# A conditional mixing and low-rank adapter kernel: all products of the loop in 128x32 column tiles

## The chip, the cores and the metric

The kernel runs on one core of a Trainium2 chip. The metric is the time of one execution on the device in microseconds (us), lower is better. A core has five engines that run their own instruction streams and meet at semaphores: TensorE (PE, with its weight loads as PEld), VectorE (DVE), ScalarE (ACT), GpSimd (POOL) and SyncE (SP), which issues the DMAs here.

## The reference

For each of 64 batch elements the input is a 128 x 2048 matrix x[b] (channels by positions). Its mixing matrix (one of 16) and its adapter (one of 8) are chosen by index:

```python
def _L0_cond_ref(x, condition, weights):
    W = weights[condition]                     # (64, 128, 128)
    return jnp.einsum('bct,bcd->bdt', x, W)
...
    B_sel = B[adapter_ids]                     # (64, 16, 2048)
    A_sel = A[adapter_ids]                     # (64, 2048, 16)
    Bx = jnp.einsum('bni,bri->bnr', x, B_sel)
    out = jnp.einsum('bnr,bor->bno', Bx, A_sel)
    return out * SCALING                       # SCALING = 1
x = x + _L0_cond_ref(x, itok_B_0_15, L0_cond_weights)
x = x + _L1_cond_ref(x, L1_cond_A, L1_cond_B, itok_B_3_7)
```

So y = (I + W)^T x, v = y B^T with rank 16, and the output is y + v A^T, all in fp32.

## The kernel before, in words

The 2048 positions of an element are 16 chunks of 128. PE computes y transposed, with positions on the partitions. All four products of a batch element b are matmuls with a stationary operand (loaded first) and a moving operand of 128 columns:

- mix (L297): for each chunk, the stationary operand is 128 columns of x_sb and the moving one w_sel, which POOL has made as W + I (L229). Four chunks are a group and fill one PSUM bank of y_ps; ACT copies each group to y_sb (L422) and counts it in the semaphore y_kept. There are four groups g = 0 to 3 in an element and three banks.
- down (L310): for each chunk, 16 columns of b_sel are stationary and y_sb moves. The chunks of a row of four go to the four column tiles of the array (tile_position (0, 32 t)), so that tile t sums the chunks 4q + t in the partitions from 32 t. DVE copies the four partial sums to part_sb (L495).
- total (L318): one product with the constant matrix spread adds the four partial sums and repeats the result in eight blocks of 16 partitions.
- DVE splits it into bf16 terms (L500 to L508), v_terms.
- up (L322): for each chunk, 128 columns of a_sel (bf16 terms of A, picked by DVE, L516) are stationary and v_terms moves. DVE adds y_sb and up_ps (L521), and SP stores the result.

The order of PE is written out by hand. In step b of the loop (a round of Fori has four steps) it is:

```python
mix(b, k, 0, landed)
down(b - 1, (k - 1) % SLOTS)
up(b - 2, (k - 2) % SLOTS)
mix(b, k, 1)
total(b - 1)
mix(b, k, 2)
mix(b, k, 3)
```

Ahead of the loop stand the products of the first four elements and the transposes of A by PE (turn, L351), behind it two ups, a down and a total. SP issues the load of x for b + 6 when mix(b + 2) is done (L172), and the store of b when DVE has added it (L186); both go through queue q1. The code of PE itself comes through queue q8.

Of the kernel before, what the change touches and what calls it, by code (L numbers as in the profile page):

```python
# [40 lines left out]
def cond_mix_adapter_kernel(nc, x, condition, adapter, mix_w, up_a, down_b, out):  # L41
# [4 lines left out]
    S, D = mix_w.shape[1:]  # L46
    P, ADAPTERS, CHUNKS, R = up_a.shape
    TILES = 4
    Q = P // TILES
# [12 lines left out]
    bank_of = [n % Y_BANKS for n in range(SLOTS * GROUPS)]  # L62
    bank_of[-1] = 1

    def bank_user_before(n):

        m = n - 1
        while bank_of[m % len(bank_of)] != bank_of[n]:
            m -= 1
        return n - m  # L70

    def banks_before(b):

        return WHOLE + (b - WHOLE) * GROUPS

    def wait(engine, sem, value):

        if not isinstance(value, int) or value > 0:
            engine.wait_ge(sem, value)

    with ExitStack() as ctx:
        def sb(name, shape, dt=F32):
            return ctx.enter_context(nc.sbuf_tensor(name, shape, dt))

        def sem(name):
            return ctx.enter_context(nc.semaphore(name))

        x_sb = [sb(f"x_sb{s}", [C, T]) for s in range(SLOTS)]
# [13 lines left out]
        w_sel = [sb(f"w_sel{s}", [C, D]) for s in range(2)]  # L102
        b_sel = [sb(f"b_sel{s}", [P, CHUNKS * R]) for s in range(2)]
        a_sel = [sb(f"a_sel{s}", [P, T], BF16) for s in range(2)]
        ident = sb("ident", [P, P])
        ident_bf = sb("ident_bf", [P, P], BF16)
        spread = sb("spread", [P, TERMS, R])
        minus_v1 = sb("minus_v1", [P, 1])
        minus_v2 = sb("minus_v2", [P, 1])
        part_sb = sb("part_sb", [P, D])  # L110
# [3 lines left out]
        v_terms = [sb(f"v_terms{s}", [P, D], BF16) for s in range(2)]  # L114

        y_ps = [ctx.enter_context(nc.psum_tensor(f"y_ps{i}", [P, BANK], F32)) for i in range(Y_BANKS)]
        up_ps = ctx.enter_context(nc.psum_tensor("up_ps", [P, CHUNKS * D], F32))
        v_ps = ctx.enter_context(nc.psum_tensor("v_ps", [P, BANK], F32))

        part_cols, v_cols = v_ps[:, 0:D], v_ps[:, D:2 * D]  # L120
# [34 lines left out]
        v_made = sem("v_made")  # L155
# [127 lines left out]

        FILLED = 5 + TERMS

        @block.tensor
        def _(pe):
            def mix(b, k, g, landed=None):

                n = k * GROUPS + g  # L290
                if g == 0:
                    pe.wait_ge(w_ready, b + 1)
                    pe.wait_ge(x_loaded[k], landed)
                wait(pe, y_kept, GROUPS * b + g - bank_user_before(n) + 1)
                for j in range(4):
                    c = 4 * g + j
                    last = nc.tensor.matmul(y_ps[bank_of[n]][:, j * D:(j + 1) * D],  # L297
                                            x_sb[k][:, c * P:(c + 1) * P], w_sel[k % 2][:, :],
                                            start=True, stop=True)
                last.then_inc(y_made, 1)  # L300

            def down(b, k):

                pe.wait_ge(y_kept, GROUPS * (b + 1))
                pe.wait_ge(b_ready, b + 1)
                wait(pe, v_step, 3 * b - 1)
                for q in range(CHUNKS // TILES):
                    for t in range(TILES):
                        c = q * TILES + t
                        last = nc.tensor.matmul(part_cols[Q * t:Q * t + R, :], b_sel[k % 2][:, c * R:(c + 1) * R],  # L310
                                                y_sb[k][:, c * D:(c + 1) * D], start=(q == 0),
                                                stop=(q == CHUNKS // TILES - 1), tile_position=(0, Q * t))
                last.then_inc(part_made, 1)

            def total(b):

                pe.wait_ge(part_kept, b + 1)
                nc.tensor.matmul(v_cols, spread[:, :, :].rearrange("p j r -> p (j r)"), part_sb[:, :],  # L318
                                 start=True, stop=True).then_inc(v_made, 1)

            def up_chunk(k, c):
                return nc.tensor.matmul(up_ps[:, c * D:(c + 1) * D], a_sel[k % 2][:, c * P:(c + 1) * P],  # L322
                                        v_terms[k % 2][:, :], start=True, stop=True)

            def up(b, k, picks=None):
                pe.wait_ge(v_split, b + 1)
                pe.wait_ge(a_ready, b if picks is None else picks)
                wait(pe, z_done, b)
                for c in range(CHUNKS):
                    last = up_chunk(k, c)  # L330
                last.then_inc(up_made, 1)

            def up_by_bank(b, k):
                pe.wait_ge(v_split, b + 1)
                pe.wait_ge(a_ready, b)
                pe.wait_ge(z_done, banks_before(b))
                for g in range(GROUPS):
                    for c in range(4 * g, 4 * g + 4):
                        last = up_chunk(k, c)
                    last.then_inc(up_made, 1)  # L340

            def turn(a):

                if a % (ADAPTERS // PARTS) == 0:
                    part = a // (ADAPTERS // PARTS)
                    pe.wait_ge(terms_dve, part + 1)
                    pe.wait_ge(terms_act, part + 1)
                wait(pe, stacked_dve, a - 1)
                wait(pe, stacked_act, a - 1)
                for c in range(CHUNKS):  # L350
                    last = nc.tensor.transpose(  # L351
                        stack_ps[a % 2][:, c * P:(c + 1) * P],
                        a_terms[:, a * CHUNKS + c, :, :].rearrange("p j r -> p (j r)"), ident_bf[:, :])
                last.then_inc(turned, 1)

            def step(b, k, landed):
# [11 lines that stand above are left out]
            pe.wait_ge(built, 4)  # L368
            for b in range(2):
                for g in range(GROUPS):  # L370
                    if (b, g) == (0, EARLY // (4 * P)):
                        pe.wait_ge(x_rest_loaded, 16)
                    mix(b, b, g, 16)
            pe.wait_ge(filled, FILLED)
            pe.wait_ge(part_cleared, 1)
            turn(0)
            turn(1)
            down(0, 0)
            mix(2, 2, 0, 16)
            mix(2, 2, 1)  # L380
            turn(2)
            turn(3)
            total(0)
            mix(2, 2, 2)
            turn(4)
            turn(5)
            mix(2, 2, 3)
            turn(6)
            turn(7)
            down(1, 1)  # L390
            mix(3, 3, 0, 16)
            total(1)
            mix(3, 3, 1)
            pe.wait_ge(stacked_dve, ADAPTERS)
            pe.wait_ge(stacked_act, ADAPTERS)
            up(0, 0, 1)
            down(2, 2)
            mix(3, 3, 2)
            mix(3, 3, 3)
            total(2)  # L400
            pe.wait_ge(a_ready_act, 1)
            up(1, 1, 1)
            with pe.Fori(1, BODIES) as i:
                for k in range(SLOTS):
                    step(i * SLOTS + k, k, i * 16 + 16)
            up_by_bank(N - 2, SLOTS - 2)
            down(N - 1, SLOTS - 1)
            total(N - 1)
            up_by_bank(N - 1, SLOTS - 1)
# [200 lines left out]
```

## Time and profile before

| What | Value |
|---|---|
| Time, median of 3 runs | 407.81 us (404.6 to 408.7) |
| Span of the profiled execution | 404.4 us |
| Lowest of the three times | 404.6 us |
| PE busy, PEld busy | 386.0 us (95%), 363.3 us (90%) |
| DVE, ACT, POOL busy | 300.0, 163.2, 63.3 us |
| DMA | 137.77 MB, mean 341 GB/s |

The span lies next to the lowest of the three times, 3.4 us under their median. Busy time counts an instruction from its start to its modelled end, so that matmuls that overlap are counted once. "L297" is line 297 of the kernel; a group names its output and inputs with the buffer numbers left out. An idle time's "issue" is one for which the profile shows no one that was waited for.

### The profile page before, as it was taken

What the parts mean: (1) busy time and instruction counts of PE and PEld (TensorE: products, weight loads), DVE (VectorE), ACT (ScalarE), POOL (GpSimd) and SP (SyncE); (2) the same over time, 40 slices, a digit from 0 to 9 for tenths busy, and PEclk for the clock granted to TensorE, in tenths of its full rate; (3) what the DMA queues carried; (4) which work ended last, traced back from release to release, by engine and by line L of the source; (5) the groups of instructions that cost most, each with busy time, mean ns of one, the idle gap of its engine ahead of it and who ended that gap; (6) DMA issues with size and microseconds to landing.
All of it is one profiled execution on the core that took longest, in us unless ns stands there. A gap on an engine that the chain in (4) does not pass through costs nothing.

```text
span 404.4 us, 14375 instructions
## 1 busy us (share of the span) xinstructions
PE 386.0 (95%) x5376; PEld 363.3 (90%) x5376; DVE 300.0 (74%) x478; ACT 163.2 (40%) x269; POOL 63.3 (16%) x150
## 2 busy tenths in 40 slices
PE   3899989999999999999999999999999999999992
PEld 3798889999999999999999999999999999999982
DVE  0977777787778777877786777778777877777785
ACT  1675333344334334433443343344334433443440
POOL 1711111111111111111111111111111111111100
PEclk9999999999999999999999999999999999999998
DMA  6984899999999999999999999999999999999837
GB/s 213 421 335 178 307 310 293 370 363 357 370 361 350 340 387 353 348 372 360 361 369 349 355 360 351 362 357 370 378 356 333 350 369 370 359 331 390 356 156 260
DMA packets 20607, 137.77 MB, mean 341 GB/s; under 512 B 2292, under 2 KB 2804, under 8 KB 4340
## 3 DMA queue, kind: packets, MB, share of 16 engines
q1 hardware_dynamic: 20596, 137.64, 94.3%
q8 instruction: 6, 0.10, 0.1%
q14 instruction: 5, 0.04, 0.0%
HBM read 70.52 MB, written 67.11 MB: 340 GB/s over the span
## 4 chain that ended last, share of the span: by engine, by line
PE 89%; DVE 3%; POOL 2%; DMA 2%; issue 1%; SPq 1%; ACT 0%; DVEq 0%; POOLq 0%
PE y_ps L297 55%; PE v_ps L310 15%; PE up_ps L322 15%; PE v_ps L318 4%; DMA w_first<-in_mix_w 1%; POOL spread L266 1%; DVE a_terms L521 1%; PE up_ps L351 1%; DVE a_terms L579 1%; ACT a_stack L433 0%; DVE a_sel L516 0%; DMA cond_sb<-in_condition 0%; SPq L176 0%; DVE v_rest L502 0%; POOLq L233 0%
## 5 line engine op out<-in xcount | busy, mean ns | idle before, releaser
L297 PE MATMUL y_ps<-w_sel,x_sb 128*128 128x128 f32 x2048 | 256.2, 279 | 6.4 <-POOL w_sel L241 6.3
L297 PEld LDWEIGHTS y_ps<-w_sel,x_sb 128*128 128x128 f32 x2048 | 241.6, 194 | 7.2 <-issue 7.0
L422 ACT COPY y_sb<-y_ps 128x512 f32<-128x512 f32 x256 | 150.3, 587 | 222.8 <-PE y_ps L297 222.7
L521 DVE TENSOR_TENSOR a_terms<-y_sb,up_ps 128x2048 f32<-128x2048 f32 x62 | 141.9, 2289 | 50.1 <-PE up_ps L322 50.1
L322 PEld LDWEIGHTS up_ps<-v_terms,a_sel 128*128 128x128 bf16 x1024 | 57.5, 98 | 16.3 <-issue 13.6
L322 PE MATMUL up_ps<-v_terms,a_sel 128*128 128x128 bf16 x1024 | 68.3, 220 | 3.2 <-DVE v_terms L508 2.3
L310 PE MATMUL v_ps<-y_sb,b_sel 128*16 128x128 f32 x2048 | 68.5, 274 | 1.4 <-issue 1.2
L229 POOL TENSOR_TENSOR w_sel<-w_all,ident 128x128 f32<-128x128 f32 x60 | 27.5, 458 | 208.1 <-PE y_ps L297 207.8
L310 PEld LDWEIGHTS v_ps<-y_sb,b_sel 128*16 128x16 f32 x2048 | 50.3, 96 | 9.4 <-issue 1.8
L516 DVE COPY a_sel<-a_stack 128x2048 bf16 x63 | 43.0, 683 | 0.6 <-ACT a_stack L433 0.6
L235 POOL COPY b_sel<-b_all 128x256 f32 x64 | 26.8, 419 | 102.1 <-PE v_ps L310 101.1
L495 DVE COPY part_sb<-v_ps 128x128 f32<-128x128 f32 x63 | 18.4, 291 | 29.6 <-PE v_ps L310 29.4
L508 DVE SCALAR_TENSOR_TENSOR v_terms<-v_second,minus_v,v_rest 128x128 bf16<-128x128 bf16 x64 | 27.2, 425 | 2.3
L318 PE MATMUL v_ps<-part_sb,spread 128*128 128x128 f32 x128 | 25.0, 277 | 0.5 <-ACT part_sb L472 0.4
L502 DVE SCALAR_TENSOR_TENSOR v_rest<-v_first,minus_v,v_ps 128x128 f32<-128x128 bf16 x64 | 22.2, 348 | 2.3
L318 PEld LDWEIGHTS v_ps<-part_sb,spread 128*128 128x128 f32 x128 | 19.4, 192 | 1.0 <-ACT part_sb L472 0.7
L505 DVE CAST v_second<-v_rest 128x128 bf16<-128x128 f32 x64 | 17.2, 269 | 2.2
L500 DVE CAST v_first<-v_ps 128x128 bf16<-128x128 f32 x64 | 18.2, 284 | 0.7 <-PE v_ps L318 0.6
L351 PE MATMUL up_ps<-ident_bf,a_terms 128*128 128x128 bf16 x128 | 7.8, 219 | 1.3 <-POOL spread L266 1.3
L351 PEld LDWEIGHTS up_ps<-ident_bf,a_terms 128*128 128x128 bf16 x128 | 7.4, 98 | 1.5 <-POOL spread L266 1.5
L433 ACT COPY a_stack<-up_ps 128x1024 bf16<-128x1024 bf16 x8 | 7.7, 1016 | 1.8 <-PE up_ps L351 1.8
L480 DVE CAST a_terms<-a_all 128x1024 bf16<-128x1024 f32 x2 | 1.5, 762 | 8.7 <-DMA a_all<-in_up_a 8.7
(29 smaller groups left out, 36.7 us busy)
## 6 DMA issues: line engine op xcount, KB each, us to landing
x_sb<-in_x SPq DMA_DIRECT2D x63, 1024.0 KB, 8.3
out_z<-a_terms SPq DMA_DIRECT2D x62, 1024.0 KB, 10.1
out_z<-a_terms SPq DMA_DIRECT2D x8, 256.0 KB, 3.0
a_all<-in_up_a SPq DMA_DIRECT2D x2, 512.0 KB, 7.0
b_all<-in_down_b SPq DMA_DIRECT2D x1, 1024.0 KB, 10.2
w_all<-in_mix_w SPq DMA_DIRECT2D x1, 1024.0 KB, 14.8
x_sb<-in_x SPq DMA_DIRECT2D x1, 768.0 KB, 4.2
w_first<-in_mix_w SPq DMA_DIRECT2D x4, 64.0 KB, 7.2
```

What stands on the lines that cost most here:

```text
L229: nc.gpsimd.tensor_tensor(w_sel[s][:, :], w_all[:, bass.ds(which * D, D)], ident[:, :], ALU.add).then_inc(w_ready, 1)
L235: nc.gpsimd.tensor_copy(b_sel[s][:, :], b_all[:, bass.ds(which * (CHUNKS * R), CHUNKS * R)]).then_inc(b_ready, 1)
L297: last = nc.tensor.matmul(y_ps[bank_of[n]][:, j * D:(j + 1) * D], x_sb[k][:, c * P:(c + 1) * P], w_sel[k % 2][:, :], start=True, stop=True)
L310: last = nc.tensor.matmul(part_cols[Q * t:Q * t + R, :], b_sel[k % 2][:, c * R:(c + 1) * R], y_sb[k][:, c * D:(c + 1) * D], start=(q == 0) ...
L318: nc.tensor.matmul(v_cols, spread[:, :, :].rearrange("p j r -> p (j r)"), part_sb[:, :], start=True, stop=True).then_inc(v_made, 1)
L322: return nc.tensor.matmul(up_ps[:, c * D:(c + 1) * D], a_sel[k % 2][:, c * P:(c + 1) * P], v_terms[k % 2][:, :], start=True, stop=True)
L351: last = nc.tensor.transpose(stack_ps[a % 2][:, c * P:(c + 1) * P], a_terms[:, a * CHUNKS + c, :, :].rearrange("p j r -> p (j r)"), ident_ ...
L422: nc.scalar.copy(y_sb[k][:, g * BANK:(g + 1) * BANK], y_ps[bank_of[k * GROUPS + g]][:, :]).then_inc(y_kept, 1)
L502: nc.vector.scalar_tensor_tensor(out=v_rest[:, :], in0=v_first[:, :], scalar=minus_v1[:, 0:1], in1=v_cols, op0=ALU.mult, op1=ALU.add).then ...
L508: nc.vector.scalar_tensor_tensor(out=v_terms[s][:, :], in0=v_second[:, :], scalar=minus_v2[:, 0:1], in1=v_rest[:, :], op0=ALU.mult, op1=AL ...
L516: nc.vector.tensor_copy(a_sel[s][:, :], a_flat[:, bass.ds(which * T, T)]).then_inc(a_ready, 1)
L521: nc.vector.tensor_tensor(z_sb[k], y_sb[k][:, :], up_ps[:, :], ALU.add).then_inc(z_done, 1)
```

## The change

Mix, total and up issue four matmuls where they issued one. Each has 32 columns of the same stationary operand, the whole moving operand, and writes 32 partitions of the same output through its own column tile. Down had this form already and is left as it is; so are the transposes of the set-up. All waits, semaphores, buffers and the order of the products stay. The lines shift by up to 8: mix is L300, down L313, total L322 and up L328.

```diff
--- before.py
+++ after.py
@@ -283,6 +283,8 @@
 
         FILLED = 5 + TERMS
 
+        spread_cols = spread[:, :, :].rearrange("p j r -> p (j r)")
+
         @block.tensor
         def _(pe):
             def mix(b, k, g, landed=None):
@@ -294,9 +296,10 @@
                 wait(pe, y_kept, GROUPS * b + g - bank_user_before(n) + 1)
                 for j in range(4):
                     c = 4 * g + j
-                    last = nc.tensor.matmul(y_ps[bank_of[n]][:, j * D:(j + 1) * D],
-                                            x_sb[k][:, c * P:(c + 1) * P], w_sel[k % 2][:, :],
-                                            start=True, stop=True)
+                    for t in range(TILES):
+                        last = nc.tensor.matmul(y_ps[bank_of[n]][Q * t:Q * (t + 1), j * D:(j + 1) * D],
+                                                x_sb[k][:, c * P + Q * t:c * P + Q * (t + 1)], w_sel[k % 2][:, :],
+                                                start=True, stop=True, tile_position=(0, Q * t))
                 last.then_inc(y_made, 1)
 
             def down(b, k):
@@ -315,12 +318,17 @@
             def total(b):
 
                 pe.wait_ge(part_kept, b + 1)
-                nc.tensor.matmul(v_cols, spread[:, :, :].rearrange("p j r -> p (j r)"), part_sb[:, :],
-                                 start=True, stop=True).then_inc(v_made, 1)
+                for t in range(TILES):
+                    last = nc.tensor.matmul(v_cols[Q * t:Q * (t + 1), :], spread_cols[:, Q * t:Q * (t + 1)],
+                                            part_sb[:, :], start=True, stop=True, tile_position=(0, Q * t))
+                last.then_inc(v_made, 1)
 
             def up_chunk(k, c):
-                return nc.tensor.matmul(up_ps[:, c * D:(c + 1) * D], a_sel[k % 2][:, c * P:(c + 1) * P],
-                                        v_terms[k % 2][:, :], start=True, stop=True)
+                for t in range(TILES):
+                    last = nc.tensor.matmul(up_ps[Q * t:Q * (t + 1), c * D:(c + 1) * D],
+                                            a_sel[k % 2][:, c * P + Q * t:c * P + Q * (t + 1)],
+                                            v_terms[k % 2][:, :], start=True, stop=True, tile_position=(0, Q * t))
+                return last
 
             def up(b, k, picks=None):
                 pe.wait_ge(v_split, b + 1)
```

On PE, the start of a round of the loop reads so before (mix group 0, down, up, mix group 1):

```order
L79 ISA [waits x_loaded0]
L297 MATMUL y_ps<-w_sel,x_sb 128x128 [waits y_kept]
L297 MATMUL y_ps<-w_sel,x_sb 128x128 x3
L79 ISA [waits b_ready,y_kept]
L310 MATMUL v_ps<-y_sb,b_sel 16x128 [waits v_step]
L310 MATMUL v_ps<-y_sb,b_sel 16x128 x15
L327 REGISTER_ALU [waits v_split]
L322 MATMUL up_ps<-v_terms,a_sel 128x128 [waits z_done,a_ready]
L322 MATMUL up_ps<-v_terms,a_sel 128x128 x15
L297 MATMUL y_ps<-w_sel,x_sb 128x128 [waits y_kept]
L297 MATMUL y_ps<-w_sel,x_sb 128x128 x3
```

After the change the same place is:

```order
L79 ISA [waits x_loaded0]
L300 MATMUL y_ps<-w_sel,x_sb 32x128 [waits y_kept]
L300 MATMUL y_ps<-w_sel,x_sb 32x128 x15
L79 ISA [waits b_ready,y_kept]
L313 MATMUL v_ps<-y_sb,b_sel 16x128 [waits v_step]
L313 MATMUL v_ps<-y_sb,b_sel 16x128 x15
L335 REGISTER_ALU [waits v_split]
L328 MATMUL up_ps<-v_terms,a_sel 32x128 [waits z_done,a_ready]
L328 MATMUL up_ps<-v_terms,a_sel 32x128 x63
L300 MATMUL y_ps<-w_sel,x_sb 32x128 [waits y_kept]
L300 MATMUL y_ps<-w_sel,x_sb 32x128 x15
```

The waits stand at the same products; between two of them there are 16 matmuls in place of 4 (mix), 64 in place of 16 (up) and, just behind these rows, 4 in place of 1 (total).

## Rows read from the trace of the kernel before

**Rows 1.** The page: head, busy shares, and what the DMAs moved in 40 slices.

```profile
span 404.4 us, 14375 instructions
...
PE 386.0 (95%) x5376; PEld 363.3 (90%) x5376; DVE 300.0 (74%) x478; ACT 163.2 (40%) x269; POOL 63.3 (16%) x150
...
GB/s 213 421 335 178 307 310 293 370 363 357 370 361 350 340 387 353 348 372 360 361 369 349 355 360 351 362 357 370 378 356 333 350 369 370 359 331 390 356 156 260
```

**Rows 2.** The page: the chain that ended last, share of the span by engine.

```profile
PE 89%; DVE 3%; POOL 2%; DMA 2%; issue 1%; SPq 1%; ACT 0%; DVEq 0%; POOLq 0%
```

**Rows 3.** The page: the costliest groups.

```profile
L297 PE MATMUL y_ps<-w_sel,x_sb 128*128 128x128 f32 x2048 | 256.2, 279 | 6.4 <-POOL w_sel L241 6.3
L297 PEld LDWEIGHTS y_ps<-w_sel,x_sb 128*128 128x128 f32 x2048 | 241.6, 194 | 7.2 <-issue 7.0
L422 ACT COPY y_sb<-y_ps 128x512 f32<-128x512 f32 x256 | 150.3, 587 | 222.8 <-PE y_ps L297 222.7
...
L310 PE MATMUL v_ps<-y_sb,b_sel 128*16 128x128 f32 x2048 | 68.5, 274 | 1.4 <-issue 1.2
...
L310 PEld LDWEIGHTS v_ps<-y_sb,b_sel 128*16 128x16 f32 x2048 | 50.3, 96 | 9.4 <-issue 1.8
```

**Rows 4.** Timeline of one step: start, length, engine, instructions [idle before, releaser].

```profile
199.69 0.59 ACT L422 COPY y_sb<-y_ps 128x512 f32<-128x512 f32 x1 [0.31 <-PE y_ps L297]
...
199.83 0.46 POOL L229 TENSOR_TENSOR w_sel<-w_all,ident 128x128 f32<-128x128 f32 x1 [3.54 <-PE y_ps L297]
...
200.47 1.07 PE L310 MATMUL v_ps<-y_sb,b_sel 128*16 128x128 f32 x32
...
201.47 1.07 PE L322 MATMUL up_ps<-v_terms,a_sel 128*128 128x128 bf16 x16
...
202.38 1.11 PE L297 MATMUL y_ps<-w_sel,x_sb 128*128 128x128 f32 x8
202.65 2.29 DVE L521 TENSOR_TENSOR a_terms<-y_sb,up_ps 128x2048 f32<-128x2048 f32 x1 [0.75 <-PE up_ps L322]
...
203.55 2.84 PE L297 MATMUL y_ps<-w_sel,x_sb 128*128 128x128 f32 x24
...
205.68 0.46 POOL L229 TENSOR_TENSOR w_sel<-w_all,ident 128x128 f32<-128x128 f32 x1 [3.54 <-PE y_ps L297]
```

**Rows 5.** Timeline of PE alone, from 199.4 us on.

```profile
199.15 1.39 PE L297 MATMUL y_ps<-w_sel,x_sb 128*128 128x128 f32 x11
```

**Rows 6.** Windows in one down: matmuls of L310 under way (x), clock, DMA share, GB/s.

```profile
200.50:200.59 0.09, 0.09 (x4) 1.00 1.08 455
200.62:200.70 0.08, 0.08 (x8) 1.00 0.49 205
200.73:200.81 0.08, 0.08 (x12) 1.00 1.69 717
```

**Rows 7.** Who waited for whom: total us, times, longest.

```profile
PEld up_ps L322 <- issue: 13.6, 60, 1.1
```

**Rows 8.** Windows of 50 us: length, busy PE, PEld, DVE, ACT, POOL (x), clock, DMA share, GB/s.

```profile
100.00:150.00 50.00, 50.00 (x717) 47.01 (x716) 37.55 (x61) 19.96 (x34) 7.69 (x18) 1.00 1.00 362
```

**Rows 9.** DMA issues from 100 to 110 us, and from 350 to 360 us.

```profile
x_sb<-in_x SPq DMA_DIRECT2D x2, 1024.0 KB, 8.5
...
x_sb<-in_x SPq DMA_DIRECT2D x2, 1024.0 KB, 8.6
```

**Rows 10.** The page: DMA queues by kind, packets, MB, share.

```profile
q8 instruction: 6, 0.10, 0.1%
```

**Rows 11.** The same queue from 0 to 95 us.

```profile
q8 instruction: 6, 0.10, 0.4%
```

**Rows 12.** The same queue from 52 to 54 us.

```profile
q8 instruction: 1, 0.02, 3.5%
```

**Rows 13.** Timeline from 54.0 to 55.2 us, in the loop's first round.

```profile
54.89 0.49 PE L310 MATMUL v_ps<-y_sb,b_sel 128*16 128x128 f32 x9 [1.21 <-issue]
54.89 0.20 PEld L310 LDWEIGHTS v_ps<-y_sb,b_sel 128*16 128x16 f32 x8 [1.49 <-issue]
```

## The prediction

> **What bounds the kernel now.** Read the shares first: TensorE (PE) is busy 95% of the span, and in the chain that ended last it holds 89% [rows 1, 2]. Then the costliest groups: mixing waits 6.4 us in all, for the first weights, and down 1.4 us, while ACT stands idle 222.8 us until PE has made y [rows 3]. So the length of the loop is the length of PE's own instruction stream: 5.85 us for one batch element, from one selection of w_sel to the next [rows 4], and 60 such steps are the loop.
>
> What PE does in a step stands in its timeline [rows 4, 5]. An fp32 product of 128x128x128 shows as two passes (2048 records for 1024 products [rows 3]), and passes that follow each other start (2.84 - 0.275) / 23 = 0.1115 us apart (0.275 us is one pass, start to end, the 279 ns of the group with its slow start left out). The bf16 products of up start (0.91 us from 201.47 to 202.38) / 16 = 0.057 us apart. The product down is already in four column tiles: 32 passes in 1.00 us. The close-up shows how: 4 passes are under way until 200.59, 8 from 200.62, 12 from 200.73, all at a granted clock of 1.00 [rows 6]. They start in fours, one for each tile, and the fours follow about 0.11 us apart, as single passes of full width do. Four column tiles thus stream side by side, and four tiled matmuls take the time of one full one, although each carries only its own columns. That is the row on which the whole change rests.
>
> **The change, part by part.** *Mixing and total.* 32 and 2 passes a step become 34 fours of passes. At 0.11 us a four (8 fours fit between 0.105 and (1.07 - 0.28) / 7 = 0.113) this is 34 x (0.1115 - 0.11) = 0.05 us less, with ends of +0.05 and -0.2. What differs from down is the weight load: 32 columns a tile, where down loads 16. A load record is 194 ns for 128 columns and 96 ns for 16 [rows 3], 0.87 ns a column, so 14 ns more a tile; the next load runs beside the matmuls, and 32 columns (28 ns) are well inside 110 ns, if the tiles load side by side. If they load one after the other, 4 x 28 = 112 ns just fills the four: about nothing again, at worst 4 x 14 = 56 ns a four, +1.9 us a step.
>
> *Up.* 16 bf16 matmuls become 64. Nothing in the trace is bf16 and tiled. Lower bound: fours at 0.057 us, as the full ones, change 0. Upper bound: PE can't start matmuls faster than it does in down, 1.00 us / 32 = 0.031 us with its switch or 0.0275 us without: 64 x 0.0275 = 1.76 us in place of 0.91, +0.85 us a step. I take the lower one: inside a four of down, the four matmuls start within 0.03 us [rows 6], so 0.0275 us is the wait for the stream and not the engine's pace. The Trainium skill speaks against it: TensorE: Matmul & The Clock Gate, Part 1, gives about 25 ns as the least distance between two matmul starts. As an estimate from that page up would take 64 x 25 ns = 1.6 us, which is the third rival below. Down's starts inside a four lie closer than the rule has it; down's mean, 27.5 ns, agrees with it.
>
> *Change of mode.* Down stands between full-width work on both sides. From its first start to the first of up are 1.00 us, eight fours are 0.88: 0.12 us for leaving the tiles, and the engine names no wait for it: "issue", 13.6 us over 60 steps, 0.23 us each [rows 4, 7]. Entering: the last mixing pass starts at 199.15 + 1.39 - 0.275 = 200.265, down at 200.47; 0.205 less 0.11 are 0.095 us [rows 5]. After up, the first full fp32 load costs another 1.11 - 0.275 - 7 x 0.1115 = 0.055 us. With everything in one mode, leaving (0.12) and the fp32 load (0.055) go. Of entering I give back only 0.03, between 0 and 0.095: down also waits for the last copy of y, which ends at 199.69 + 0.59 = 200.28, 0.19 us before down starts [rows 4], and this wait takes the place of the switch. TensorEngine Tiling (Array Packing) of the Trainium skill says under Key Properties that a change of the tiling mode drains the engine; by that rule alone the full 0.095 us would come back, and the forecast would be 4 us lower.
>
> The sum for a step is 0.05 + 0.12 + 0.055 + 0.03 = 0.255 us, and over the 60 steps of the loop and what stands of a step around it (61) it is 15.6 us, say 16. The set-up gains nothing: its transposes stay full, so that it has two more switches (0.2 us), beside waits.
>
> *Who is next?* DVE is busy 37.55 us in 50 [rows 8], 4.4 us a step of 5.6: no bound. Its sum waits for up and up for its sum; 2.29 us are done 2.3 us before the next up. The DMA queues are the nearest: their share is 1.00 at 362 GB/s, and 2.1 MB in 5.59 us would be 375 GB/s. But loads land 8.5 us after issue near 100 us as near 350 us [rows 9], so no backlog builds up; packets of a slice came at up to 421 GB/s [rows 1]. I count nothing and keep this as a rival.
>
> *Code.* The instructions of PE in a step, loads and matmuls, rise from 2 x (32 + 2 + 32 + 16) = 164 to 2 x (128 + 8 + 32 + 64) = 464, those of a round of four steps from 656 to 1856. The whole text of PE has 128 products of mixing, 128 of down and 8 of total with two passes each, and 128 of up and 128 transposes with one, each with its load: 2 x 784 = 1568 instructions now. PE's instruction queue q8 brought 6 packets of 16 KB for it, all before 95 us [rows 10, 11]; a part was there at the start, so one packet is about 250 instructions. A round is then 43 KB now and 121 KB after. How late code looks stands in the first round: in the middle of down, where no wait is, both halves of PE stood still for 1.2 and 1.49 us with "issue" as cause, after a packet had come between 52 and 54 us [rows 12, 13]. That was for a packet that PE uses up in 250 / 164 x 5.85 = 8.9 us; afterwards it uses one up in 250 / 464 x 5.6 = 3.0 us. The change adds 128 x 12 + 8 x 12 + 128 x 6 = 2400 instructions, some ten packets for the first pass. At 1.49 us each that is 15 us, hidden it is 0. As only one of the six shows such a gap, and as a PE that stands still sends no new loads that could be in the way, I take 5 us.
>
> The total is 404.4 - 16 + 5 = 393 us of span. The span shown is that of an execution at the low end of the times (404.6 is the lowest); the median of the three runs lies 3.4 us above it. So the forecast is **397 us**, and its own range 390 to 403.
>
> **Rivals.** *First: the round no longer stays on the chip.* 43 KB stay: after 95 us, with eleven rounds to go, no code is fetched [rows 10, 11]. Whether 121 KB do, no row says. If not, each of the 15 rounds fetches some 8 packets again, beside a data queue at a share of 1.00. The price is that of the one late packet, 1.49 us, less what is covered: 0.5 to 1.5 us, so 60 to 180 us, and the time 450 to 570 us; where only the return to the round's start misses, 15 x 1.5 to 3 us, 420 to 440 us. It decides from the point at which less code is held than a round has. Chance 0.27. Advanced Engine Details and Errata of the Trainium skill, ISA Cache, gives TensorE 128 KB in lines of 16 KB; by that a round of 121 KB fits, with no line to spare, and this rival falls.
>
> *Second: the DMA queues become the bound.* Against it are the steady landings; for it the share of 1.00. The step stays at 5.8 us: 404 to 408 us. Chance 0.10.
>
> *Third: PE can't issue bf16 tiles at 0.014 us each.* Then up takes 1.76 us, +0.85 us a step, +52 us: 397 + 52 = 449 us. Chance 0.10. With it goes the case of tiles that load one after another in mixing, up to +116 us, 0.02.
>
> *Fourth: the first pass of code costs as much as the modes give back,* 15 us in place of 5: 407 us, chance 0.06. That the change doesn't do what it says can be left out: the order shows every product in 32-column pieces but down, which had them.
>
> **The numbers.** 397 us with 0.45 for its case. A measurement of this kernel tells about 1% from no change, so 403.7 and 411.9 us are the bounds. Faster: the forecast's case and a little of the second, 0.47. Same: most of the second and the fourth, 0.14. Slower: code that is fetched again, 0.27, slow issue or loads, 0.12: 0.39. The range reaches from 386 (full 0.095 for entering, no late code) to 470: above that lie the worse half of the first rival and serial loads.
>
> **What would show it.** A step of about 5.59 us between two selections of w_sel; the "issue" of up's loads gone from 13.6 us to near 0; up's 64 matmuls in 0.9 us (step right) or 1.7 (third rival); mixing passes in fours 0.11 us apart; q8 at some 16 packets (forecast) or over 100 (first rival), and PE idle with "issue" inside the loop's rounds. The forecast is wrong if q8 goes on after the first round, or if PE begins to wait for x_sb.

## The result, and the profile after

The changed kernel takes **722.23 us** (median of 4 runs, 713.06 to 749.49), the kernel before 406.79 us beside it (404.6 to 408.7, 4 runs). The ratio is 1.764, 95% interval 1.751 to 1.776: it is slower by 76%. The ratio and its interval compare fast runs alone (713.06 and 719.65 us of the changed kernel; its two longer runs count as slow), which is why it is a little under the ratio of the medians. The prediction said 397 us and a range that ended at 470.

The page after is that of the shortest execution, 713.06 us. Its head, busy time, clock, code queue, chain and costliest group:

```profile
span 711.3 us, 33575 instructions
...
PE 471.4 (66%) x14976; PEld 436.0 (61%) x14976; DVE 297.7 (42%) x478; ACT 163.4 (23%) x269; POOL 65.8 (9%) x150
...
PEclk9998798888988987888798887977889889788898
...
q8 instruction: 141, 2.31, 1.4%
...
PE 64%; issue 31%; POOL 2%; DVE 1%; DMA 1%; SPq 0%; ACT 0%; POOLq 0%; DVEq 0%
...
L300 PE MATMUL y_ps<-w_sel,x_sb 128*32 128x128 f32 x8192 | 322.8, 309 | 194.1 <-issue 187.6
```

Against [rows 1, 2], PE went from 95% to 66% of the span and from 89% to 64% of the chain, where 31% are now "issue": time in which the engine waited for nothing that the profile shows. Mixing alone idles 194.1 us, where [rows 3] have 6.4. The granted clock (PEclk, tenths of full speed in 40 slices) moves between 7 and 9, with a mean of 0.844. Before, it was 9 in all slices but the last:

```profile
PEclk9999999999999999999999999999999999999998
```

And q8, which brought 6 packets [rows 10], brought 141. Of them, 124 came behind 95 us, where before there was none [rows 11]. The queue from 95 to 710 us:

```profile
q8 instruction: 124, 2.03, 1.4%
```

Who waited for whom (total us, times, longest), PE's part:

```profile
PE y_ps L300 <- issue: 187.6, 62, 6.5
...
PE up_ps L328 <- issue: 34.5, 26, 4.4
```

These are 222 us in which PE stood still. One such gap in the timeline of PE (start, length, instructions, idle time before):

```profile
299.75 1.47 PE L300 MATMUL y_ps<-w_sel,x_sb 128*32 128x128 f32 x43
307.30 1.94 PE L300 MATMUL y_ps<-w_sel,x_sb 128*32 128x128 f32 x32 [6.07 <-issue]
309.00 1.94 PE L313 MATMUL v_ps<-y_sb,b_sel 128*16 128x128 f32 x32
310.71 0.88 PE L328 MATMUL up_ps<-v_terms,a_sel 128*32 128x128 bf16 x25
313.51 0.74 PE L328 MATMUL up_ps<-v_terms,a_sel 128*32 128x128 bf16 x39 [1.92 <-issue]
```

The last matmul before the first gap starts at 299.75 + 1.47 - 0.27 = 300.95, the next at 307.30. Both belong to mixing, and the profile names no engine that was waited for. The 32 passes behind the gap and the down behind them are the first group of a step, here the first of a round: the trace has the jump back to the round's start at 300.44 us. The second gap stands in the middle of up, after 25 of its 64 matmuls, where the program has no wait at all. In the windows (length, busy PE, PEld, DVE, ACT, POOL, clock, DMA share, GB/s) the engine does nothing and then goes on at a clock of 0.50:

```profile
302.00:307.20 5.20, 0.00 (x0) 0.00 (x0) 0.61 (x2) 0.00 (x0) 0.00 (x0) 0.75 0.90 277
307.30:309.00 1.70, 1.70 (x32) 1.60 (x36) 0.00 (x0) 0.00 (x0) 0.00 (x0) 0.50 0.96 371
```

At the half clock the 32 passes of a mixing group, eight fours, lie between 307.30 and 309.00: 0.21 us a four in place of 0.11. Code packets in the first gap, from 302.5 to 305 us:

```profile
q8 instruction: 2, 0.03, 6.4%
```

Counted over the whole trace, the gaps stand at fixed places of PE's text. In each of the 14 later rounds there is one where the round begins, 2.2 to 6.5 us long, 68 us in all. All others of over 0.6 us in these rounds stand a multiple of 256 instructions apart: at 1985, 2241, 2497, 2754, 3010 and 3522 of those that the trace records, to within one. So a packet of 16 KB holds 256 instructions.

Where no packet is late, the step is what was forecast. Two selections of w_sel in the same kernel (timeline of POOL):

```profile
117.14 0.46 POOL L229 TENSOR_TENSOR w_sel<-w_all,ident 128x128 f32<-128x128 f32 x1 [10.80 <-PE y_ps L300]
...
122.72 0.46 POOL L229 TENSOR_TENSOR w_sel<-w_all,ident 128x128 f32<-128x128 f32 x1 [3.35 <-PE y_ps L300]
```

122.72 - 117.14 = 5.58 us, against 5.85 in [rows 4] and the 5.59 of the prediction. So the tiles did what they should, in ten of the loop's 59 distances between selections (5.58 to 5.69 us); the others were stretched by code.

### The profile page after: what moved, and what is told of

It is laid out like the page before. It is cut to its first block, busy times and chain, and to the rows that moved or that the text cites. A ratio compares the mean times of both kernels' runs of the same rounds, so it can differ in the third digit from the quotient of the medians.

```text
span 711.3 us, 33575 instructions
## 1 busy us (share of the span) xinstructions
PE 471.4 (66%) x14976; PEld 436.0 (61%) x14976; DVE 297.7 (42%) x478; ACT 163.4 (23%) x269; POOL 65.8 (9%) x150
## 4 chain that ended last, share of the span: by engine, by line
PE 64%; issue 31%; POOL 2%; DVE 1%; DMA 1%; SPq 0%; ACT 0%; POOLq 0%; DVEq 0%
PE y_ps L300 40%; PE v_ps L313 10%; PE up_ps L328 10%; PE v_ps L322 3%; PE up_ps L359 1%; POOL w_sel L229 1%; POOL spread L266 1%; DMA w_first<-in_mix_w 1%; DVE a_terms L529 0%; ACT a_stack L441 0%; DVE a_terms L587 0%; DMA cond_sb<-in_condition 0%; SPq L176 0%; POOL w_sel L241 0%; DVE v_rest L510 0%
## 5 line engine op out<-in xcount | busy, mean ns | idle before, releaser
L300 PE MATMUL y_ps<-w_sel,x_sb 128*32 128x128 f32 x8192 | 322.8, 309 | 194.1 <-issue 187.6
L300 PEld LDWEIGHTS y_ps<-w_sel,x_sb 128*32 128x32 f32 x8192 | 279.9, 126 | 212.2 <-issue 211.1
L328 PE MATMUL up_ps<-v_terms,a_sel 128*32 128x128 bf16 x4096 | 89.0, 234 | 36.8 <-issue 34.5
L328 PEld LDWEIGHTS up_ps<-v_terms,a_sel 128*32 128x32 bf16 x4096 | 79.1, 104 | 44.0 <-issue 41.4
L313 PE MATMUL v_ps<-y_sb,b_sel 128*16 128x128 f32 x2048 | 92.4, 323 | 0.6 <-issue 0.6
L313 PEld LDWEIGHTS v_ps<-y_sb,b_sel 128*16 128x16 f32 x2048 | 72.3, 115 | 9.0 <-issue 5.5
L229 POOL TENSOR_TENSOR w_sel<-w_all,ident 128x128 f32<-128x128 f32 x60 | 30.9, 515 | 359.2 <-PE y_ps L300 358.9
L322 PE MATMUL v_ps<-part_sb,spread 128*32 128x128 f32 x512 | 35.9, 320 | 0.7 <-DVE part_sb L503 0.4
L322 PEld LDWEIGHTS v_ps<-part_sb,spread 128*32 128x32 f32 x512 | 23.4, 131 | 1.4 <-DVE part_sb L503 0.6
L533 DVE COPY a_stack<-up_ps 128x1024 bf16<-128x1024 bf16 x8 | 5.4, 688 | 6.7 <-PE up_ps L359 6.7
```

The lines of the kernel that those rows point to most:

```text
L229: nc.gpsimd.tensor_tensor(w_sel[s][:, :], w_all[:, bass.ds(which * D, D)], ident[:, :], ALU.add).then_inc(w_ready, 1)
L300: last = nc.tensor.matmul(y_ps[bank_of[n]][Q * t:Q * (t + 1), j * D:(j + 1) * D], x_sb[k][:, c * P + Q * t:c * P + Q * (t + 1)], w_sel[k % ...
L322: last = nc.tensor.matmul(v_cols[Q * t:Q * (t + 1), :], spread_cols[:, Q * t:Q * (t + 1)], part_sb[:, :], start=True, stop=True, tile_posi ...
L328: last = nc.tensor.matmul(up_ps[Q * t:Q * (t + 1), c * D:(c + 1) * D], a_sel[k % 2][:, c * P + Q * t:c * P + Q * (t + 1)], v_terms[k % 2][ ...
```

## The experiments

Ten kernels ran. "Theory A" is that the lost time is code: the text of a round no longer stays where PE fetches it from. "Theory B" is that the tiles, the fourfold number of instructions or the clock are slow by themselves.

**round12.** PE's round written out for 12 steps instead of 4; the same matmuls of full width are executed.

```diff
-            with pe.Fori(1, BODIES) as i:
-                for k in range(SLOTS):
-                    step(i * SLOTS + k, k, i * 16 + 16)
+            with pe.Fori(0, 5) as i:
+                for k in range(12):
+                    step(i * 12 + (SLOTS + k), k % SLOTS, i * 48 + (32 + 16 * (k // SLOTS)))
```

> The kernel before with one thing changed: PE's round in the loop is written out for 12 steps in place of 4 (5 rounds in place of 15). PE executes the same matmuls in the same order, all of full width but down; only the text grows: a round is about 129 KB in place of 43 KB. Theory A (the slowdown of the change is code that no longer stays on the chip and is fetched in every round): the instruction queue q8 brings some 9 packets in each of 5 rounds, about 50 in all, in place of 6. Since PE uses up a packet in about 8.9 us here (3.0 us in the changed kernel), fewer of them come late: 408 to 450 us. Theory B (column tiles themselves are slow in long streams, or the clock falls because of them, and code is no cause): time as before, 404 to 409 us, no gaps, whatever q8 shows.

Measured: 444.67 us, ratio 1.092 (1.084 to 1.100), as theory A had it. Head and q8 of its page, then its waits:

```profile
span 442.8 us, 14345 instructions
...
q8 instruction: 51, 0.84, 0.7%
```

```profile
PE y_ps L297 <- issue: 21.4, 5, 5.1
...
PE v_ps L310 <- issue: 5.1, 8, 1.2
```

Without one tiled instruction more, a longer text alone brings the same picture: q8 with 51 packets, and 26.5 us of PE in gaps. Theory B has no place for this. Most packets are hidden here, since PE takes 8.9 us for the code of one. Four of the five gaps in mixing stand at the four jumps back to the round's start, 5.0 to 5.1 us each; the longest in down, 1.2 us, stand at the instruction where the late packet of the kernel before stood. The gaps are 26.5 of the 39 us lost; the rest was not taken apart. From one jump to the next the trace has 10, 10, 10 and 11 packets.

**round8.** The same for 8 steps, 86 KB.

```diff
+            with pe.Fori(0, 7) as i:
+                for k in range(8):
+                    step(i * 8 + (SLOTS + k), k % SLOTS, i * 32 + (32 + 16 * (k // SLOTS)))
+            for b in range(60, 64):
+                step(b, b % SLOTS, 16 * (b // SLOTS) + 16)
```

> The kernel before with PE's round written out for 8 steps (7 rounds and 4 steps behind them): about 86 KB a round, again the same matmuls. Theory A with a store of 128 KB: the round stays, q8 brings each part once, 12 packets, 404 to 412 us. Theory A with a store of 64 KB: q8 brings 6 packets a round, about 45, and late ones cost 0 to 30 us. Theory B: as before, 404 to 409 us.

Measured: 405.59 us, ratio 1.000 (0.997 to 1.003).

```profile
q8 instruction: 11, 0.18, 0.2%
```

11 packets: a round of 86 KB stays. A store of 64 KB is out.

**mix_tiled** and **up_tiled.** The changed kernel with up, and with mixing, put back to full width.

```diff
 # mix_tiled
-                for t in range(TILES):
-                    last = nc.tensor.matmul(up_ps[Q * t:Q * (t + 1), c * D:(c + 1) * D],
...
+                return nc.tensor.matmul(up_ps[:, c * D:(c + 1) * D], a_sel[k % 2][:, c * P:(c + 1) * P],
 # up_tiled
-                    for t in range(TILES):
-                        last = nc.tensor.matmul(y_ps[bank_of[n]][Q * t:Q * (t + 1), j * D:(j + 1) * D],
...
+                    last = nc.tensor.matmul(y_ps[bank_of[n]][:, j * D:(j + 1) * D],
```

> The changed kernel with up put back to full width: mixing and total are tiled (down was). A round is about 94 KB, a packet of code is used up in about 3.9 us. Theory A with a store of 128 KB: q8 about 13 packets, no gaps in the loop; the entry into down no longer changes the mode but up does on both sides, so the step is 5.75 to 5.85 us and the time 400 to 410 us. Theory A with less room: q8 near 100 packets and 500 to 640 us. Theory B (tiled mixing is slow by itself): gaps or slow passes with few packets on q8, and most of the change's 307 us, as mixing holds two thirds of the tiled work.

> The changed kernel with mixing put back to full width: up and total are tiled (down was). A round is about 70 KB. Theory A with a store of 128 KB: q8 about 10 packets; down and up share a mode, then mixing changes it, so the step stays within 0.1 us of 5.85: 402 to 412 us. Theory A with 64 KB: q8 about 80 packets, 430 to 560 us. Theory B: bf16 tiles slow by themselves, up's 64 matmuls in over 1.5 us, 440 us or more.

Measured: mix_tiled 418.24 us, ratio 1.032 (1.029 to 1.035); up_tiled 431.79 us, ratio 1.067 (1.063 to 1.071). Both lie above what theory A with a store of 128 KB had said, though neither fetches its round again. First mix_tiled: q8 of its page, and two rows of PE's timeline.

```profile
q8 instruction: 12, 0.20, 0.2%
```

```profile
68.86 0.93 PE L300 MATMUL y_ps<-w_sel,x_sb 128*32 128x128 f32 x25 [1.56 <-issue]
...
76.82 4.70 PE L300 MATMUL y_ps<-w_sel,x_sb 128*32 128x128 f32 x82 [3.40 <-issue]
```

Two selections of w_sel of mix_tiled, far from the start:

```profile
302.88 0.46 POOL L229 TENSOR_TENSOR w_sel<-w_all,ident 128x128 f32<-128x128 f32 x1 [3.60 <-PE y_ps L300]
...
308.71 0.46 POOL L229 TENSOR_TENSOR w_sel<-w_all,ident 128x128 f32<-128x128 f32 x1 [3.60 <-PE y_ps L300]
```

Its step is 5.83 us, inside the expectation; the 13 us over the kernel before (15 in the profiled execution, spans of 419.2 and 404.4 us) are paid in the first pass through the code: among others gaps of 1.56 and 3.40 us before 77 us, and the half clock behind the second one (82 passes in 4.70 us). From 87 us on all distances between selections are 5.82 to 5.84 us. Late code of a first pass was expected in the prediction, at 5 us; here it is nearly three times that.

Then up_tiled, whose q8 brought 9 packets: four rows of one step.

```profile
202.73 1.01 PEld L327 LDWEIGHTS up_ps<-v_terms,a_sel 128*32 128x32 bf16 x64
202.84 1.08 PE L327 MATMUL up_ps<-v_terms,a_sel 128*32 128x128 bf16 x64
...
204.93 0.43 PE L321 MATMUL v_ps<-part_sb,spread 128*32 128x128 f32 x8
...
205.29 1.64 PEld L299 LDWEIGHTS y_ps<-w_sel,x_sb 128*128 128x128 f32 x14 [0.20 <-issue]
```

Up's 64 bf16 matmuls start within 1.08 - 0.22 = 0.86 us, so theory B is wrong for up. What my expectation left out is total: it was tiled between two mixing groups of full width, so that this kernel changes the mode four times a step, not twice. The idle 0.20 us before 205.29 is such a change. The selections give a step of 6.21 us, 0.36 more than before, and 60 x 0.36 = 22 us are most of the 26. That total's two changes are the cause of the 0.36 is argued from the order of the products; no run had total alone put back to full width.

**slots3_full, slots3_tiled, slots3_all_tiled.** To keep the tiles and shrink the round, x, y and z got three slots (and the selected weights three buffers), so that a round has three steps. In slots3_tiled only the loop is tiled, in slots3_all_tiled everything is.

```diff
-    SLOTS = 4
+    SLOTS = 3
+    FIRST = 4
...
-    bank_of[-1] = 1
...
+            form[0] = True     # slots3_full: False
+            with pe.Fori(0, ROUNDS) as i:
+                for j in range(SLOTS):
+                    k = FIRST + j
+                    step(i * SLOTS + k, k % SLOTS, i * 16 + 16 * (k // SLOTS + 1))
+            form[0] = False    # slots3_all_tiled: True
```

> The kernel before, with three slots for x, y, z (and three buffers for the selected weights) in place of four, so that the loop is 20 rounds of three steps. All products of full width but down. It is the control for the next two. PE's round is 32.5 KB of code. Both theories: step 5.85 us, 403 to 410 us; if three slots are too few for loads that take 8.3 us, PE waits for x_sb and it is slower, which the next two then share.

> The same with the loop's products in column tiles, as the change has them, and the set-up and the last two elements of full width. A step executes the same 464 loads and matmuls as in the changed kernel, but the round of three steps is 89 KB of code, not 118 KB. Theory A (the time went into code that is fetched again in every round): q8 some 10 packets, step 5.58 us as in the undisturbed steps of the changed kernel, and 16 us less than slots3_full in the loop, of which the first pass through the round gives back 5 to 15 us: 388 to 402 us. Theory B (4 times as many instructions are slow by themselves, or the clock falls from them): step well over 5.85 us and 500 us or more.

> The same with the set-up and the last elements tiled as well: all products as in the changed kernel, the text 3578 instructions. Theory A: as slots3_tiled plus the late packets of the longer set-up, 5 more packets, 3 to 15 us more: 395 to 415 us. Theory B: 500 us or more.

Measured, ratios to the kernel before: slots3_full 408.01 us, 1.006 (1.002 to 1.010); slots3_tiled **399.03 us**, 0.985 (0.982 to 0.989); slots3_all_tiled 407.29 us, 1.004 (1.002 to 1.007). Pages in this order:

```profile
span 404.1 us, 14456 instructions
...
q8 instruction: 5, 0.08, 0.1%
```

```profile
span 397.7 us, 32456 instructions
...
PE 373.3 (94%) x14376; PEld 357.4 (90%) x14376; DVE 297.8 (75%) x478; ACT 162.6 (41%) x269; POOL 64.3 (16%) x150
...
q8 instruction: 9, 0.15, 0.2%
```

```profile
span 405.6 us, 33656 instructions
...
PE 375.5 (93%) x14976; PEld 358.1 (88%) x14976; DVE 297.7 (73%) x478; ACT 163.0 (40%) x269; POOL 64.6 (16%) x150
...
q8 instruction: 14, 0.23, 0.2%
```

slots3_all_tiled executes the same 14976 loads and 14976 matmuls as the changed kernel and takes 407 us in place of 722. What differs is a round of 89 KB in place of 118 KB, with 14 packets in place of 141, and the three slots, which alone leave the time where it was (slots3_full). Theory B is out. PE is busy 375.5 us in it and 471.4 in the changed kernel, 96 us more. In the changed kernel's trace 170 us of PE's busy time lie at the half clock, which is about 85 us lost, against 7 us in slots3_all_tiled (3 lost): the half clock is about 82 of the 96. slots3_tiled is 1.5% faster than the kernel before, the only run of this case that gains. One of its steps:

```profile
199.59 2.87 PE L306 MATMUL y_ps<-w_sel,x_sb 128*32 128x128 f32 x96
...
201.73 0.46 POOL L229 TENSOR_TENSOR w_sel<-w_all,ident 128x128 f32<-128x128 f32 x1 [3.35 <-PE y_ps L306]
...
202.32 1.07 PE L319 MATMUL v_ps<-y_sb,b_sel 128*16 128x128 f32 x32
...
203.20 1.08 PE L339 MATMUL up_ps<-v_terms,a_sel 128*32 128x128 bf16 x64
...
204.09 1.06 PE L306 MATMUL y_ps<-w_sel,x_sb 128*32 128x128 f32 x32
```

It shows each term of the prediction. Between down (202.32) and up (203.20) lie 0.88 us, eight fours, where [rows 4] have 1.00: leaving the tiles costs nothing now. Up takes 0.89 us. Mixing behind it starts without its slow first load. The last pass of mixing starts at 199.59 + 2.87 - 0.275 = 202.185, down 0.135 us later, 0.025 more than a four; before it was 0.095 more. The next selection of w_sel is 5.60 us on (most of the others 5.58 or 5.59):

```profile
207.33 0.52 POOL L229 TENSOR_TENSOR w_sel<-w_all,ident 128x128 f32<-128x128 f32 x1 [3.35 <-PE y_ps L306]
```

The DMA queues follow: a window of 250 us of the loop (columns as in [rows 8]) has 375 GB/s where the one of before had 362, and PE busy throughout.

```profile
100.00:350.00 250.00, 250.00 (x10403) 241.25 (x10396) 196.68 (x315) 105.11 (x179) 39.62 (x90) 1.00 1.00 375
```

**after_few_bytes.** The changed kernel with an eighth of the bytes on q1; most of x is not loaded and most of the output is left out.

```diff
+                    sp.dma_start(x_sb[slot][:, :FEW], x[b, :, :FEW]).then_inc(x_loaded[slot], 16)
...
-                sp.dma_start(out[b, :, :], z_sb[slot]).then_inc(z_stored[slot], 16)
+                sp.dma_start(out[b, :, :FEW], z_sb[slot][:, :FEW]).then_inc(z_stored[slot], 16)
```

> The changed kernel, with an eighth of the data on the queue: from element 6 on a load brings only 256 of the 2048 columns of x, and a store writes only 256, the rest is left out. PE's instructions are the same. Theory A1 (code is fetched again each round, and a packet is late because it stands among the loads and stores of q1): q8 still 141 packets, but the gaps shrink to under 1 us each and the time to 400 to 480 us. Theory A2 (a fetch is slow by itself, 3 us and more from request to use): q8 141 packets and 650 to 720 us.

Measured: 546.56 us, ratio 1.354 (1.345 to 1.364), between the two.

```profile
PE 415.9 (76%) x14976; PEld 383.8 (71%) x14976; DVE 299.3 (55%) x478; ACT 163.2 (30%) x269; POOL 65.1 (12%) x150
...
q8 instruction: 141, 2.31, 1.9%
```

```profile
PE y_ps L304 <- issue: 98.5, 66, 3.5
...
PE up_ps L332 <- issue: 12.7, 15, 1.0
```

The same 141 packets, but 111 us of gaps in place of 222, and 416 us of PE busy in place of 471. So about half of the stall is that code stands among loads and stores, and half is there with q1 at 15.6% of the DMA engines' time as well. Neither A1 nor A2 alone is right. The trace says where the second half stands: 46 of the 111 us are 14 gaps at the jumps back to the round's start, 3.0 to 3.5 us each, though the packets are as short as elsewhere (about 1 us); nearly all the rest stands where one part of the text ends and the next begins. Between two jumps there are 9 packets each time. Why the jump costs more than the other places, no run tells.

**up7_at_813 and up7_at_1701.** Is the limit one of bytes? The same round of 105 KB, begun at two places of the text.

```diff
+                if not form[0] or c >= 7:
+                    return nc.tensor.matmul(up_ps[:, c * D:(c + 1) * D], a_sel[k % 2][:, c * P:(c + 1) * P],
...
+            form = [False]     # up7_at_1701: [True]
...
+            form[0] = True
             with pe.Fori(1, BODIES) as i:
```

> Rounds of four steps as in the changed kernel; in the loop mixing, down, total and 7 of the 16 chunks of up are tiled, the other 9 chunks are of full width; the set-up and the last elements are of full width. The round is 1676 instructions, 105 KB, and begins at instruction 813 of PE's text. If code comes in parts of 256 instructions, whose borders stand where the late packet of the kernel before puts one (instruction 1227), the round lies in 7 such parts. Theory A (a round that touches 8 parts is fetched again each time, one of 7 is not): q8 about 12 packets, 400 to 425 us. A plain limit in bytes between 94 and 118 KB says the same of this kernel and the next, whichever way it falls.

> The very same round of 105 KB, but the set-up and the last elements have the loop's forms, so that the round begins at instruction 1701 and touches 8 parts instead of 7. Theory A: q8 over 100 packets (15 rounds of 8) and 500 to 700 us. A plain limit in bytes: as up7_at_813, with some 4 more packets for the longer set-up and 3 to 15 us for them.

Measured: up7_at_813 419.91 us, ratio 1.031 (1.026 to 1.036); up7_at_1701 733.64 us, 1.807 (1.797 to 1.816), more than theory A's 500 to 700 us, as its price of a late packet was again too low.

```profile
span 418.5 us, 29231 instructions
...
q8 instruction: 10, 0.16, 0.2%
```

```profile
span 731.0 us, 30119 instructions
...
q8 instruction: 140, 2.29, 1.3%
```

Instruction for instruction the same round, and 314 us between the two. Only the set-up differs in form: other than was expected, the last elements are tiled in both, as the edit leaves the form on behind the loop. slots3_tiled and slots3_all_tiled, which differ in the set-up too, lie 8 us apart. It is not the bytes but the number of parts of 256 instructions that the round touches: with the border that the late packet of the kernel before gives (instruction 1227), the rounds of 3, 4, 5, 6 and 7 parts stayed (slots3_full, before, up_tiled, round8 and the two tiled slots3 kernels, mix_tiled and up7_at_813) and those of 8 and 9 did not (the changed kernel, up7_at_1701, round12). The gaps of the changed kernel bear the border out. In instructions that the trace records, the late packet of the kernel before stands at 1218, and those gaps stand 3, 4, 5, 6, 7 and 9 times 256 behind it, to within one.

## Why the prediction was wrong

**The step that failed is the one on code.** Its term in the sum, 5 us, held only if the round of about 121 KB (118 KB by the later count) stays and q8 brings some 16 packets; no row said that it stays. The round touches eight parts and did not stay: 141 packets, and some 323 us in place of the 5. Behind 95 us the 124 packets fall on 14 rounds of 44 us (four steps of 11), 9 a round: its eight parts and one more. round12, with nine parts, has ten. The counts suggest that the one more is the part behind the round's end, fetched ahead; that was not tried apart.

**The first rival was the right mechanism, at too low a price.** It said 60 to 180 us more and at most 570 us, from the one late packet of [rows 12, 13]. The bill: the span grew by 711.3 - 404.4 = 307 us, though the tiles gave 16 back, so code took 323. The gaps of PE are 222 of it, the half clock about 82, and some 19 us are not accounted for. Three things were missing in the price. The late packet before was one alone; here PE used one up in about 3 us, among the loads and stores, and gaps went up to 6.5 us. The 14 jumps back to the round's start cost 68 us, 4.9 each, where the rival's small case had 1.5 to 3 us for such a return. And PE ran at the half clock behind gaps; I had priced no clock. The sentence on the Trainium skill in that rival is where a reading failed: Advanced Engine Details and Errata, ISA Cache, has 128 KB in lines of 16 KB for TensorE, which is eight lines, and I took that as room for a round of 121 KB, in bytes. The runs show that a round that touches seven lines stays and one that touches eight does not. If one line more than the round's is fetched each time, as the counts suggest, the page's size agrees with both: seven and one are eight lines.

**First passes.** 5 us for ten more packets was too low where the loop is tiled: mix_tiled lost 13 us, and slots3_all_tiled against slots3_tiled 8 us for the set-up and end alone. slots3_tiled should have been 404 - 16 = 388 us without them and has a span of 397.7.

**The terms of the tiles held.** Mixing in fours 0.11 us apart; up's 64 in 0.89 us (0.91 said), so the third rival falls, with a start every 14 ns on average. TensorE: Matmul & The Clock Gate of the Trainium skill, Part 1, has about 25 ns as the least distance between two starts; across column tiles the measurement does not agree with it. Leaving the tiles gave its 0.12 us; entering gave 0.07 of its 0.095 us, where I had taken 0.03. The drain at a change of mode that TensorEngine Tiling (Array Packing) of the Trainium skill has under Key Properties would have given all of it. The undisturbed step was forecast at 5.59 us and is 5.58: the sum of the terms came out, with entering 0.04 us too small and the others together some 0.025 too large.

**The second rival** falls too: at 375 GB/s PE was busy in all 250 us of the window.

**The fourth,** that code's first pass eats what the modes give back, describes slots3_all_tiled, another kernel: 407 us, what it said. In the changed kernel the first pass can't be told from the later ones.

**Small slips.** After 95 us more than twelve rounds were to go, not eleven, and the terms named for the lower end of the range add up to 388 us, not 386. Neither bears on the outcome.

## What to carry to other kernels

Before a loop's instructions are multiplied, count the text of a round, and count in which parts of 256 instructions it begins and ends: one part too many cost 314 us here, with the same instructions in the round. Tiles that replace one matmul by four are right only in a loop that stays short enough, and gains of some per cent from fewer mode changes are of the size of what the first pass through longer code costs. Where a round no longer stays, its jump back is a dear place: about 5 us each in round12 and in the changed kernel. Where "issue" stands in the middle of a matmul group with no wait, look at the instruction queue's packets.

## What the runs showed of the hardware

- The code of TensorE is fetched again in each round of a loop that touches eight parts of 256 instructions (16 KB packets): 10 packets and 419.91 us with seven, 140 packets and 733.64 us with eight. Each round then brings one packet more than it has parts (9 for eight, 10 for nine).
- The gap at the jump back to such a round's start is 5.0 to 5.1 us in round12, 2.2 to 6.5 us in the changed kernel and 3.0 to 3.5 us with an eighth of the bytes on q1.
- Four column tiles of 128x32 stream side by side also for 32 stationary columns and for bf16: 64 matmuls in 0.89 us, as 16 of full width in 0.91.
- A change between full width and column tiles costs about 0.1 us each way: 0.12 us leaving and 0.095 us entering, of which 0.07 came back when all was tiled. up_tiled, with two more changes a step, has a step 0.36 us longer.
- Behind gaps such as the one of 6.07 us that ends at 307.30 the clock was granted at 0.50 (1.2 in place of 2.4 GHz), and a four of passes took 0.21 us in place of 0.11.
